# Attention over 72 key tiles: the softmax statistics per tile or per group of four tiles, and where the lagging products stand

**Profiler page.** One profiled execution on the slowest core, in us unless ns is written; L12 is line 12 of the kernel. 1 busy time (PEld: TensorE's weight loads), 2 busy tenths in 40 slices (PEclk: granted clock), 3 DMA queues, 4 the chain that ended last, 5 costly groups with the idle time before them and its releaser, 6 DMA issues.

```text
span 1964.6 us, 27510 instructions; the slowest of 8 cores (1962.2 to 1964.6 us)
## 1 busy us (share of the span) xinstructions
PE 1781.1 (91%) x10236; PEld 892.3 (45%) x10236; DVE 1888.2 (96%) x2181; ACT 1741.3 (89%) x2261; POOL 228.9 (12%) x369
## 2 busy tenths in 40 slices
PE   7999999989999999999999997888888888888887
PEld 3666666654444444444444453333333333333333
DVE  7999999999999999999999989999999999999998
ACT  5888888978888888888888869999999999999998
POOL 6111111130000000000000012111111111111111
PEclk8999999999999999999999999999999999999999
DMA  2000000000000000000000020000000000000000
GB/s 59 1 1 1 1 1 1 1 1 2 1 1 1 1 1 1 2 1 1 1 1 1 1 49 1 1 1 1 1 1 1 1 1 0 1 1 1 0 1 13
DMA packets 2655, 7.69 MB, mean 4 GB/s; under 512 B 424, under 2 KB 696, under 8 KB 2456
## 3 DMA queue, kind: packets, MB, share of 16 engines
q1 hardware_dynamic: 2520, 5.93, 1.2%
HBM read 2.90 MB, written 0.59 MB: 2 GB/s over the span
## 4 chain that ended last, share of the span: by engine, by line
DVE 30%; PE 13%; ACT 5%; issue 4%; DVEq 0%; ACTq 0%
DVE stat L754 28%; PE ps L382 5%; PE ps L391 5%; ACT ps L664 4%; ACT p_third L664 1%; PE ps L481 1%; DVE stat L786 1%; DVE stat L792 1%; DVE stat L828 1%; DVE z_sb L723 1%; PE ps L526 0%; PE ps L396 0%; ACT p L611 0%; PE ps L466 0%; PE ps L423 0%
## 5 line engine op out<-in xcount | busy, mean ns | idle before, releaser
L754 DVE TENSOR_REDUCE stat<-ps 128x1 f32<-128x1024 f32 x648 | 747.1, 1215 | 11.1 <-PE ps L481 10.9
L611 ACT ACTIVATE p<-ps 128x1536 f32<-128x1536 f32 x432 | 604.6, 1451 | 96.5 <-PE ps L382 90.5
L742 DVE TENSOR_TENSOR psum_p<-p,psum_p 128x1536 f32<-128x1536 f32 (+1 forms) x426 | 661.7, 1617 | 21.0 <-ACT p L611 19.1
L481 PE MATMUL ps<-psd,th 128*128 128x512 f32 x1296 | 470.7, 447 | 140.9 <-ACT ps L664 64.0
L664 ACT ACTIVATE ps<-ps,stat 128x1024 f32<-128x1024 f32 x432 | 470.2, 1088 | 17.3 <-DVE stat L754 17.2
L711 DVE CUSTOM_DVE_ANT_1 absd<-ps,absd 128x920 f32<-128x920 f32 (+1 forms) x360 | 381.7, 1115 | 11.9 <-PE ps L331 10.5
L382 PE MATMUL ps<-th,ph 128*128 128x512 f32 x1296 | 375.2, 422 | 4.5 <-ACT p L611 3.0
L331 PE MATMUL ps<-psd,th 128*128 128x460 f32 (+1 forms) x1440 | 377.1, 400 | 1.5 <-DVE part L711 0.7
L481 PEld LDWEIGHTS ps<-psd,th 128*128 128x128 f32 x1296 | 195.0, 188 | 397.8 <-ACT ps L664 229.6
L569 ACT ACTIVATE absd<-ps 128x920 f32<-128x920 f32 (+1 forms) x360 | 322.7, 940 | 26.3 <-PE ps L331 11.5
L391 PE MATMUL ps<-p,gT 128*32 128x384 f32 x3456 | 335.3, 494 | 2.8 <-ACT z_sb L596 2.0
(11 more groups left out here) (86 smaller groups left out, 647.7 us busy)
## 6 DMA issues: line engine op xcount, KB each, us to landing
x_sb<-x SPq DMA_DIRECT2D x9, 256.0 KB, 7.1
psd<-qk SPq DMA_DIRECT2D x6, 192.0 KB, 2.9
th<-qk SPq DMA_DIRECT2D x1, 576.0 KB, 6.7
w<-wpack SPq DMA_DIRECT2D x1, 531.0 KB, 3.8
out<-x_sb SPq DMA_DIRECT2D x2, 256.0 KB, 2.1
th<-qk SPq DMA_DIRECT2D x1, 384.0 KB, 4.6
th<-qk SPq DMA_DIRECT2D x1, 192.0 KB, 3.5
th<-nmT SPq DMA_DIRECT2D x6, 12.0 KB
```

Source lines behind the costliest of these rows:

```text
L481: mm = nc.tensor.matmul(buffer(r)[:, c, :], th[:, t * 128:(t + 1) * 128], psd[:, at:at + BANK], start=True, stop=True)
L611: nc.scalar.activation(p0[:, g % P_SLOTS, :], unit(g).rearrange("p a n -> p (a n)"), ACT.Exp)\
L742: nc.vector.tensor_tensor(total, mine, total, ALU.add).then_inc(p_summed, 1)
L754: nc.vector.tensor_reduce(stat[:, t % 2, NM + j:NM + j + 1], buffer(r).rearrange("p a n -> p (a n)"), AX.X, ALU.max, negate=True).then_inc ...
```

**Old kernel.**

- time, three runs: 1965.84, 1981.95, 2003.0 us; median 1981.95 us
- the profiled execution's own time: 1966.43 us
- its span, slowest core: 1964.6 us (the eight cores: 1962.2 to 1964.6 us)
- busy, whole span: PE 91%, DVE 96%, ACT 89%, POOL 12%
- granted TensorE clock, mean of the core: 0.993
- chain that ended last: DVE 30%, PE 13%, ACT 5% of the span; DVE L754 alone 28%

**Reference program.**

```python
def _L0_conv_ref(x, Wg, bg, Wt, bt, Wp, bp, Wo, bo):      # x: 2 x 64 x 96 x 96
    g, theta, phi = proj(Wg, bg), proj(Wt, bt), proj(Wp, bp)
    att = softmax(einsum('bcn,bcm->bnm', theta, phi), axis=-1)
    y = einsum('bnm,bcm->bcn', att, g)
    return einsum('bcn,oc->bon', y, Wo) + bo[None, :, None] + x

def _L1_conv_ref(x, Wq, bq, Wk, bk, Wv, bv):
    q = einsum('dc,bcn->bnd', Wq, xf) + bq
    k = einsum('dc,bcn->bdn', Wk, xf) + bk[:, None]
    v = einsum('dc,bcn->bdn', Wv, xf) + bv[:, None]
    attn = softmax(einsum('bnd,bdm->bnm', q, k), axis=-2)
    return einsum('bcm,bnm->bcn', v, attn) + x
```

**Patch.** In the last stage the 72 tiles are put into 22 groups for the statistics: of 1, 1 and 2 tiles, then sixteen groups of 4, then 2, 1 and 1. For each group VectorE takes the minima in one instruction, GpSimd subtracts the chunk maxima from them, ScalarE takes the exponential of the differences in place, GpSimd multiplies by the sums, VectorE adds them up and takes the reciprocals, and GpSimd forms the weights and weighs the values of all the group's tiles in one instruction. The last tile keeps the earlier path. The statistics live in tensors of their own, twice buffered by group. The kept exponentials of the first two chunks have six places rather than three; four of them lie where q and k were before the stage. A fill now follows every second score chunk, the last of a tile's four three chunks ahead of the next, beginning at the seventh chunk after the group's end, and follows every chunk near the end; a flush stands at the start of a tile, four tiles after its own.

```diff
@@ -96,25 +96,47 @@
     NJ = len(CHUNKS)
     OWN_CHUNKS = 3
     JW = 2 * BANK
-    P_RING, X_RING = 3, 2
-    GROUP = 4
-    KEPT = 2 * GROUP
+    X_RING = 2
+    P_EARLY, P_LATE = 2, 4
+    P_RING = P_EARLY + P_LATE
+    KEPT = 8
 
     PIECES = [(k, c) for k in range(OWN_BLOCKS) for c in range(2)]
-    FILL_AT = ((1, 5), (1, 8), (2, 1), (2, 3))
     PW1 = BANK // 2
-    FLUSH_AT = 7
     BUFFERS = 3
 
+
+    GT1 = 4
+    GROUPS = [range(0, 1), range(1, 2), range(2, 4)] + [range(t, t + GT1) for t in range(GT1, T - GT1, GT1)]
+    GROUPS += [range(T - 4, T - 2), range(T - 2, T - 1), range(T - 1, T)]
+    NG = len(GROUPS)
+    GROUP_OF = {t: i for i, tiles in enumerate(GROUPS) for t in tiles}
+    assert T % GT1 == 0 and KEPT % GT1 == 0
+
+    FLUSHES = [range(t, t + GT1) for t in range(0, T, GT1)]
+    NF = len(FLUSHES)
+    FLUSH_OF = {t: i for i, tiles in enumerate(FLUSHES) for t in tiles}
+    FLUSH_AT = {min(tiles.stop + GT1, T - 2): i for i, tiles in enumerate(FLUSHES[:-1])}
+
+    READY = 6
+    FILL_AFTER, at = {}, 0
+    for t in range(T - 1):
+        ready = GROUPS[GROUP_OF[t]].stop * NJ + READY
+        for piece in range(len(PIECES)):
+            at = max(at + (2 if piece < len(PIECES) - 1 else 3) if ready < (T - 4) * NJ else at + 1, ready)
+            if at < T * NJ:
+                FILL_AFTER[divmod(at, NJ)] = (t, piece)
+
     SLOTS = []
-    for t in range(T + 1):
-        for j in range(NJ if t < T else 0):
+    for t in range(T):
+        if t in FLUSH_AT:
+            SLOTS.append(("flush", FLUSH_AT[t], 0))
+        for j in range(NJ):
             SLOTS.append(("scores", t, j))
-            if j == FLUSH_AT and t and t % GROUP == 0:
-                SLOTS.append(("flush", t // GROUP - 1, 0))
-    SLOTS.append(("flush", T // GROUP - 1, 0))
-    assert T % GROUP == 0
+    SLOTS.append(("flush", NF - 1, 0))
 
     ctx = ExitStack()
     with ctx:
@@ -150,14 +172,24 @@
                 z_sb = sb("z_sb", [128, 2, QW], F32, pass_b)
                 yn = sb("yn", [128, 2 * THIRDS, QW], F32, pass_b)
         with ExitStack() as l1:
-            qk_hi = sb("qk_hi", [128, QK_BANKS, QW], F32R, l1)
-            qk = sb("qk", [128, H], F32R, l1)
             vT = sb("vT", [128, T * C], F32, l1)
-            p1 = sb("p1", [128, P_RING, 2, JW], F32, l1)
+            p1_early = sb("p1_early", [128, P_EARLY, 2, JW], F32, l1)
             p1_third = sb("p1_third", [128, X_RING, JW], F32, l1)
             p1_extra = sb("p1_extra", [128, KEPT, 2, EXTRA], F32, l1)
             vw = sb("vw", [128, KEPT, OWN_CHUNKS, C], F32, l1)
-            stat = sb("stat", [128, 2, 4 * NJ + 3], F32, l1)
+            negm = sb("negm", [128, 2, GT1, NJ], F32, l1)
+            ssum = sb("ssum", [128, 2, GT1, NJ], F32, l1)
+            factor = sb("factor", [128, 2, GT1, NJ], F32, l1)
+            scaled = sb("scaled", [128, 2, GT1, NJ], F32, l1)
+            least = sb("least", [128, 2, GT1], F32, l1)
+            tile_sum = sb("tile_sum", [128, 2, GT1], F32, l1)
+            inv = sb("inv", [128, 2, GT1], F32, l1)
+            weight = sb("weight", [128, GT1, OWN_CHUNKS], F32, l1)
+            with ExitStack() as change:
+                qk_hi = sb("qk_hi", [128, QK_BANKS, QW], F32R, change)
+                qk = sb("qk", [128, H], F32R, change)
+            with ExitStack() as steady:
+                p1_late = sb("p1_late", [128, P_LATE, 2, JW], F32, steady)
 
         ps = ctx.enter_context(nc.psum_tensor("ps", [128, 8, BANK], F32))
...
@@ -257,7 +290,12 @@
             return sum(s[0] == kind for s in SLOTS[:r + 1])
 
-        NM, SS, EE, ES, MIN, SUM, INV = 0, NJ, 2 * NJ, 3 * NJ, 4 * NJ, 4 * NJ + 1, 4 * NJ + 2
+        def place(t):
+
+            return GROUP_OF[t] % 2, t - GROUPS[GROUP_OF[t]].start
+
+        def p1(t):
+            return p1_early[:, t % P_RING] if t % P_RING < P_EARLY else p1_late[:, t % P_RING - P_EARLY]
 
         block = ctx.enter_context(nc.Block())
...
@@ -497,11 +535,11 @@
             def fill(t, piece):
                 k, c = PIECES[piece]
                 if piece == 0:
-                    pe.wait_ge(*((vw_done, t + 1) if t < T - 1 else (last_vw_done, 1)))
+                    pe.wait_ge(*((vw_done, GROUP_OF[t] + 1) if t < T - 1 else (last_vw_done, 1)))
                 for h in range(2):
 
                     mm = nc.tensor.matmul(ps[C * h:C * h + C, 6 + k, c * PW1:(c + 1) * PW1], vw[:, t % KEPT, h, :],
-                                          p1[:, t % P_RING, h, k * BANK + c * PW1:k * BANK + (c + 1) * PW1],
+                                          p1(t)[:, h, k * BANK + c * PW1:k * BANK + (c + 1) * PW1],
                                           start=(t == 0 and c == 0), stop=(t == T - 1), skip_group_check=True)
                 mm.then_inc(fill_mm, 1)
@@ -512,19 +550,19 @@
                     else:
                         pe.wait_ge(flush_added, count(r - BUFFERS, "flush"))
                 if kind == "flush":
-                    if t == T // GROUP - 1:
-                        for piece, (later, _) in enumerate(FILL_AT):
-                            if later == 2:
-                                fill(T - 2, piece)
-                    pe.wait_ge(extra_kept, (t + 1) * GROUP)
-                    for n in range(GROUP):
-                        if t * GROUP + n == T - 1:
+                    tiles = FLUSHES[t]
+                    pe.wait_ge(extra_kept, tiles.stop)
+                    pe.wait_ge(vw_done, GROUP_OF[min(tiles.stop, T - 1) - 1] + 1)
+                    if t == NF - 1:
+                        for n in (T - 2, T - 1):
                             for piece in range(len(PIECES)):
-                                fill(T - 1, piece)
-                        at = (t * GROUP + n) % KEPT
+                                if (n, piece) not in FILL_AFTER.values():
+                                    fill(n, piece)
+                    for n in tiles:
                         for h in range(2):
-                            mm = nc.tensor.matmul(buffer(r)[C * h:C * h + C, 0, 0:EXTRA], vw[:, at, 2, :],
-                                                  p1_extra[:, at, h, :], start=(n == 0), stop=(n == GROUP - 1))
+                            mm = nc.tensor.matmul(buffer(r)[C * h:C * h + C, 0, 0:EXTRA], vw[:, n % KEPT, 2, :],
+                                                  p1_extra[:, n % KEPT, h, :], start=(n == tiles.start),
+                                                  stop=(n == tiles.stop - 1))
                     mm.then_inc(flush_mm, 1)
                     continue
                 if t == 0 and j == 2:
@@ -536,9 +574,8 @@
                     pe.wait_ge(v_out, V_JOBS)
                 if r:
                     scores1(r)
-                for piece, (later, after) in enumerate(FILL_AT):
-                    if t >= later and j == after:
-                        fill(t - later, piece)
+                if (t, j) in FILL_AFTER:
+                    fill(*FILL_AFTER[t, j])
 
         @block.scalar
         def _(act):
@@ -633,39 +670,45 @@
                     v_copy(k)
 
-            def factors(t):
-                st = stat[:, t % 2, :]
-                act.wait_ge(m_min, t + 1)
-                if t >= 2:
-                    act.wait_ge(vw_done, t - 1)
-                nc.scalar.activation(st[:, EE:EE + NJ], st[:, NM:NM + NJ], ACT.Exp,
-                                     bias=st[:, MIN:MIN + 1], scale=-1.0).then_inc(m_exp, 1)
+            def factors(i):
+                act.wait_ge(m_diff, i + 1)
+                f = factor[:, i % 2, 0:len(GROUPS[i]), :]
+                nc.scalar.activation(f, f, ACT.Exp).then_inc(m_exp, 1)
+
+            def last_factors():
+                s = (NG - 1) % 2
+                act.wait_ge(m_min, NG)
+                act.wait_ge(vw_done, NG - 2)
+                nc.scalar.activation(factor[:, s, 0, :], negm[:, s, 0, :], ACT.Exp, bias=least[:, s, 0:1], scale=-1.0)\
+                    .then_inc(m_exp, 1)
 
             for r, (kind, t, j) in enumerate(SLOTS):
                 if kind == "flush":
                     continue
-                st = stat[:, t % 2, :]
-                if t and j == 0:
-                    factors(t - 1)
+                s, n = place(t)
+                if t and j == 0 and n == 0:
+                    factors(GROUP_OF[t] - 1)
+                    if GROUP_OF[t] >= 2:
+                        act.wait_ge(m_scaled, GROUP_OF[t] - 1)
                 act.wait_ge(t_max, count(r, "scores"))
-                if j == 0 and t >= 2:
-                    act.wait_ge(m_sum, t - 1)
                 scores = buffer(r).rearrange("p a n -> p (a n)")
                 if j < 2:
+                    if j == 0 and t == P_EARLY:
+                        act.wait_ge(k_in, 32)
                     if j == 0 and t >= P_RING:
                         act.wait_ge(fill_mm, len(PIECES) * (t - P_RING + 1))
-                    to = p1[:, t % P_RING, j, :]
+                    to = p1(t)[:, j, :]
                 elif j == 2:
```

(123 more changed lines are left out.)

**Predicted.** VectorE was taken to set the last stage's pace. From 1966.4 us: minus 24 (statistics), minus 3 (hidden minimum), plus 3 (end fills) gives 1942; plus 2 for coupling gives 1944 us, between 1930 and 1966.

**After the run.** The edit saved 1.2% of the run time.

The change makes the kernel faster by 1.2%: 1945.23, 1945.99, 1946.7 and 1953.43 us, median 1946.35 us, against 1965.84 to 2003.0 us in four runs of the kernel before, a ratio of 0.9884 with a 95% interval of [0.9851, 0.9918]. The ratio leaves out runs in which one die was disturbed, which is why it is not the quotient of the medians. The profiled execution took 1945.23 us, its span 1943.5 us against 1964.6 us, 21.1 us less.

A forecast was written before the change was run, and what follows sets the result against it.

The forecast's parts named there:

- The term for the statistics: VectorE, last stage: 22 groups need statistics instead of 72 tiles, so 50 x 0.48 = 24 us leave VectorE.
- the flush would hide the minimum: VectorE at group boundaries: the flush's bubble may hide the group's minimum, about 0.2 us x 17 = 3 us gained.
- ScalarE would not take over: ScalarE, last stage: it loses most of its 0.29 us per tile too, so it should not become the limit.
- one fill in two chunks just fits: TensorE: chunk starts 1.25 us apart with a fill, 1.01 us without; the 2.26 us pair equals two VectorE steps.
- The strongest way to the other side: Rival: without VectorE's pauses each of 288 fill pieces costs 0.12 us, 35 us, about 1977 us; no separate chance given.
- GpSimd's part off the path: GpSimd's added statistics work: the factors wait for it, but the group's last exponential covers that; no cost counted.
- The term for the end: Last tiles: 27 fill pieces follow chunk after chunk, costing 27 x 0.12 = 3 us.
- The 2 us added for coupling in the score buffers: Allowance of 2 us for coupling in the three score buffers, raising the sum from 1942 to 1944 us.

**Why the prediction was right.**

The prediction was 1944 us, between 1930 and 1966 us, and the kernel took 1945.2 to 1953.4 us, median 1946.35 us. The main cause of the gain is VectorE's statistics: where this stage ran at VectorE's pace, one chunk maximum every 1.13 us, each tile's minimum, weighted sum and reciprocal stopped that pace for about 0.45 us, and the change has them once per four tiles. With nothing but VectorE's three instructions put back for the 50 tiles that no longer need them, the ratio to the kernel before was 1.0024, [0.998, 1.0067], against 0.9884, and four tiles took 43.45 us where the changed kernel takes 42.10 us and the kernel before 43.67 us.

- **The term for the statistics, 50 sets of 0.48 us gone, 24 us, was right.** Fifteen full groups gained 23.4 us, 1.57 us each: three sets at 0.45 us, by the run with the instructions put back, and 0.22 us for the fourth tile's minimum, which is the next term. So 45 of the 50 sets gave some 20 us where the sum had 21.6 us. Groups of two rather than four cost 0.42 us for one more set. Why a set for four tiles costs little more than one for a single tile is in the rows: the minimum takes 163 ns over 9 elements and 191 ns over 36.
- In the Trainium skill, the page "VectorE: DVE Perf Modes" says in its section on the TRN2 errata that an operation that reads SBUF pays a fixed extra per instruction, which many small tiles pay again and again and a large one once. The trace agrees: four times the elements cost 28 ns more.
- **That the flush would hide the minimum, 0.2 us per group, was right.** Between the last maximum before a flush and the first one after it VectorE's starts are about 2.15 us apart in both kernels, in the kernel before with the flush alone and after it with the flush and the minimum. That is the 0.22 us per group that the run with VectorE's instructions put back still gained.
- **That ScalarE would not take over was right, but with less room than the prediction allowed it.** ScalarE's 0.29 us per tile lay behind VectorE's pauses before: even with it ScalarE waited 0.20 us for VectorE at each tile's third chunk. With its instruction put back for 50 tiles and VectorE left free, each cost 0.11 us of VectorE's pace, 0.32 us per group. So taking VectorE's pauses away without those of ScalarE would have given back about 5 us of the gain (16 groups x 0.32 us). ScalarE's share of the chain of waits rose from 5% to 26% without its being the one limit: its step, 1.09 us where work waits for it, and VectorE's 1.13 us lie so close that the chain may well be followed back through either.
- **That one fill in two chunks just fits was right, and it mattered more than the prediction said.** In the steady groups VectorE waits for TensorE only at flushes, 0.48 us each. The strongest way to the other side, in which each of the 288 pieces would have cost 0.12 us, 35 us in all, did not come about. With the 16 pieces of a group set behind 16 chunks in a row, a group took 43.67 us at full TensorE clock, which gives back all that the statistics gain, and 45.6 to 46.9 us where the clock was granted at less; the kernel was slower than before, ratio 1.0206, [1.0112, 1.0299]. So the even places gain nothing by themselves, but grouping the statistics without them would have been a loss.
- **The term that was missed is the start of the stage.** The sum counted four sets of statistics as saved in the first eight tiles, and one flush fewer stands there now, together near 3 us; those tiles took 1.0 us more, so some 4 us are missing. Some 1.2 us of them were lost in the second tile, 13.08 us against 11.90 us. The prediction had GpSimd's part off the path because the group's last exponential covers it. That holds in the steady groups, but after the first tile GpSimd was still adding the bias to v until 1180.60 us, so that ScalarE stood 0.89 us for the differences and TensorE 1.46 us for ScalarE. From 1185 to 1195 us the granted clock was then 0.64 (0.83 before). Another 2.4 us were lost to the clock in tiles 4 to 7. The groups of one and two tiles leave no fill between 1208 and 1221 us; from 1215 to 1225 us the granted clock is 0.55 (1.00 before), and VectorE then waits 0.98 us and 0.70 us for scores. On cores 1 and 6 of the same execution the clock stayed at 1.00 there, and the four tiles took 41.2 us instead of 43.6 us.
- **The term for the end, 27 pieces at 0.12 us, 3 us, was right in size by luck.** After tile 67 the stage took 3.5 us more, of which the pieces account for 1.4 us. Sixteen maxima, with pieces after 13 of their chunks, took 19.32 us instead of 18.20 us, and the next two runs of seven 0.1 and 0.2 us more. One flush more stands there, about 1 us, against one set of statistics less, 0.45 us. The last 1.8 us are the tail behind the last minimum, 7.4 us instead of 5.6 us: TensorE had nothing to do for 3.0 us (2.0 us before), and in the 5 us after that its granted clock was 0.66 (1.00 before). That last part was not the same everywhere: on cores 3 and 7 TensorE stood for as long, the clock stayed at 1.00, and the sixteen matmuls below took 1.95 us as in the kernel before.

The second tile after, ScalarE's factors and TensorE's score matmuls, from their timelines:

```profile
1181.26 0.21 ACT L676 ACTIVATE factor<-factor 128x9 f32<-128x9 f32 x1 [0.89 <-POOL factor L935]
```

```profile
1182.62 3.41 PE L519 MATMUL ps<-psd,th 128*128 128x512 f32 x6 [1.46 <-ACT p_early L707]
```

The tail's fills, TensorE's timeline, first after and then before:

```profile
1936.45 3.50 PE L541 MATMUL ps<-p_late,vw 128*64 128x256 f32 x16 [3.01 <-DVE vw L859]
```

```profile
1959.25 1.95 PE L503 MATMUL ps<-p,vw 128*64 128x256 f32 x16 [1.99 <-DVE vw L800]
```

Part of the agreement is chance. Against the sum the start of the stage lost about 3 us (one flush moved from there to the end), and the steady groups and the end about 1 us each. The 2 us added for coupling in the score buffers, to which nothing in the steady groups answers, made up for part of it. So did the first chunk maximum, which came 2.05 us earlier in the profiled execution than in the one before. Nothing of the change acts ahead of it. On cores 0, 3, 4 and 6 of the same two executions that maximum stood between 1165.1 and 1166.2 us, so it is a spread between cores rather than a gain.

**What to carry to other kernels.**

Where an engine paces a pipeline and its small instructions stop it, the gap between two starts of its main instruction is the price of the small ones, and a set for four tiles at once costs nearly what one for a single tile does; place it where the pace is broken anyway. When the pauses go, what lay hidden behind them (here 0.29 us per tile on ScalarE and the products between score chunks) has to go or be spread as well, or part or all of the gain is given back. Work that is covered in the steady state need not be covered at the start, where an engine may still be at something else. Read the TensorE clock after any change of the order: work of the same amount, bunched, lowered it.

**What the runs showed of the hardware.**

TensorE's granted clock fell without a long pause of the engine. With the fills bunched, chunks without them kept it busy for 0.73 us of each 1.13 us with no gap over 0.51 us, and some 6 us into such a stretch the clock went from 1.00 to 0.50, which is 1.2 of its 2.4 GHz; a chunk's matmuls then took 1.16 us instead of 0.73 us. In another group the same stretch ran at 1.00 to its end, and what tells the two apart was not tried. The changed kernel has one such stretch, at the start of the stage: on six cores the clock fell in it, on two it did not. In the changed kernel, with a fill to every second or third chunk, the clock is 1.00 from 1250 to 1900 us.

The Trainium skill, page "TensorE: Matmul & The Clock Gate", section "What's actually happening", says that the clock is gated by how busy the engine has been of late, with half rate as the default that activity lifts. The trace agrees on the half rate, 0.50, and on the clock's return once the fills had begun again: with the first of them at 1632.68 us, it was 0.80 from 1634 us and 1.00 from 1638 us.

ScalarE's step for a 1024-wide exponential with its sums, written to SBUF, is 1.09 us when it has work waiting and 1.13 us at VectorE's pace; the busy time of the row, 1.11 us, does not tell the two apart.
